# Three-head attention layer of a graph network: centring folded into the first head's weights, norm passes spread out, and unread bf16 products before each pair's matmuls

## The chip, the cores and the metric

The kernel runs on one core of one Trainium2 chip, as one launch. The metric is the device time of that launch in microseconds (us), the median of several executions. A core has a matrix engine (TensorE, "PE"; its weight loads are listed as "PEld"), a vector engine (VectorE, "DVE"), a scalar engine (ScalarE, "ACT"), a general engine that also issues the indirect DMAs here (GpSimd, "POOL") and SyncE ("SP"), which issues plain DMAs. Each engine works through its own instructions in order; they wait for one another through semaphores.

## What is computed

Four graph layers, one after the other, over 50,000 nodes of 64 features and 50,000 edges sorted by destination. The last one, cut from the reference, is the one that changes:

```python
def _transformer_conv(x, src, dst, edge_attr, Wq, bq, Wk, bk, Wv, bv, We, Wskip, bskip):
    q, k, v = x @ Wq.T + bq, x @ Wk.T + bk, x @ Wv.T + bv
    e = edge_attr @ We.T
    ke = k[src] + e
    logits = jnp.sum(q[dst] * ke, axis=-1) / jnp.sqrt(jnp.float32(d))
    m = jax.ops.segment_max(logits, dst, num_segments=n)
    ex = jnp.exp(logits - m[dst])
    alpha = ex / jax.ops.segment_sum(ex, dst, num_segments=n)[dst]
    out = jax.ops.segment_sum((v[src] + e) * alpha[:, None], dst, num_segments=n)
    return out + x @ Wskip.T + bskip

s = jnp.zeros((X.shape[0], D), X.dtype)
for i in range(K):                       # K = 3 heads
    out = _transformer_conv(X, src, dst, edge_attr, Wq[i], ...)
    s = _layer_norm(s + out, gamma[i], beta[i])
return jax.nn.relu(s)
```

Around it stands `x = _layernorm(x + layer(x))`. So each node passes four norms in this layer: one after each head, and a last one after the relu and the residual. Before the first of them, the sum is the first head's output alone.

## The kernel before, in words

`build` runs five stages one after the other on the path that this input takes: two passes of a Chebyshev layer (`window_cheb`), an edge filter (`window_filter`), a one-head attention (`attention`) and the three-head layer (`transformer`). The nodes are cut into 500 tiles of 100, and the edges of a tile fill at most 128 slots, so all sums over destinations are products with a 128 x 100 matrix of zeros and ones.

**The three-head layer, `transformer`.** The work is counted in steps (`st`). A pair is two tiles, a group is ten pairs (20 tiles), and there are 250 pairs in 25 groups. In step `st` the first half of the work is done for pair `st`, and the second half for pair `st - LB`, with `LB = 14`:

- POOL gathers the 64 source features of each edge, four tiles (a "quad") at a time, three quads ahead of use (`gather`, L2051).
- PE turns the quad (`turn_rows`, L2093), spreads the node features over the edges with the matrix `hotT` (`spread`, L2103 into `pD`), and multiplies the edge rows with the folded weights of all heads (`products`, L2112 into `pY`, 387 columns: keys against queries for three heads, and values of three heads). `pY` is two buffers, used in turn, so `products(p)` waits until VectorE has read pair `p - 2` (`s_prod`).
- ACT copies the values out (`copy_value`, L2197), DVE makes the logits (`dots`, L2299 and L2302).
- At the end of a group the logits are turned (`turn_logits`, L2146), DVE finds the maxima (`maxima`, L2307 to L2309), ACT takes the exponential (L2214), DVE the weights (`weights`, L2313 to L2318), and PE turns them back (`turn_alpha`, L2154).
- DVE weighs the values (`weigh`, L2327), PE sums over the edges and adds the skip product (`sums`, L2135 and L2136 into the single buffer `pO`), ACT copies the result to `o` (`copy_out`, L2210). `sums(p)` waits until that copy of pair `p - 1` is done (`s_Os`).
- A whole group, 100 x 1280 numbers at a time, then passes the four norms. A pass is: mean and subtraction on DVE (`centre`, L2346 to L2348), square on ACT (L2225), its mean on DVE (`variance`, L2353, L2354), the inverse root on ACT (L2230, L2232), a Newton step and the product on DVE (`normalise`, L2360 to L2365), and gamma and the next head's output, or gamma and beta, on POOL (`scale_and_add`, L2058 to L2066).
- DVE also makes the zero-one matrices: `hotT` (L2283) and `hot` (L2288), two of each per group.

What sets the order is the code's order inside each engine's step loop. For the norms that is `norm_at`: the centring of pass `i` of a group falls in step `CHAIN + 4 i` after the group's start, its variance one step later, `normalise` two and `scale_and_add` three steps later. So in some steps DVE does the centring of one group and the `normalise` of another.

**The filter stage, `window_filter`,** is not changed but for the form of one call. It calls `keep_busy` (L1343 to L1346): three bf16 products of 128 x 512 columns into a bank `pF` that nothing reads, at three places per batch of five tiles, nine in all.

## Time and profile before

| | us |
|---|---|
| median of three runs | 5497.77 |
| the three runs | 5484.13 to 5499.58 |
| the profiled execution, its own time | 5492.27 |
| its span, first to last instruction | 5486.9 |
| the profiled execution's other figures: PE busy | 4573.5 (83% of the span) |
| DVE busy | 3648.1 (66%) |
| POOL busy | 3138.4 (57%) |
| ACT busy | 1463.8 (27%) |
| stretch of the three-head layer from its first gathered rows on PE to the end | 3500 to 5486.9 |

The profile lists, for each line of the kernel and each engine, how long its instructions were busy, how long one took, and what the engine waited for just before. "PEclk", also called the granted clock, is the TensorE clock as a share of full speed: it stands at one of two levels, 1.2 GHz (0.50) and 2.4 GHz (1.00), and a figure between them is the mean over a stretch. Idle time of an engine is put down to whatever released it. A row of the timeline that merges several instructions ("x4") lasts from the start of the first to the end of the last, and since matmuls overlap, the time between two rows' starts is the better price. A 32-bit product is recorded as two matmuls, so "L2112 x4" is the two tiles of a pair.

### The profile page before, as it was taken

The page shows a single profiled execution, that of the slowest core. Times are in us where ns is not written, and L with a number is a line of the kernel's source. Part 1 is how long each engine was busy: PE and PEld are TensorE (multiplying, and loading weights), DVE is VectorE, ACT ScalarE, POOL GpSimd, SP SyncE. Part 2 cuts the span into 40 slices and gives each one's busy share as a digit, 9 for nine tenths or more (in the row PEclk, how much of TensorE's full clock was granted, in tenths as well). Part 3 has the DMA queues.
Part 4 walks back from the last instruction along what each step waited for, and adds up shares of the span by engine and source line. Part 5 has one row for each costly group of instructions (what it writes and reads, how often), then busy time and mean ns, then how long its engine had stood idle before and what let it go on. Part 6 is the DMA issues. An engine that isn't in the chain of part 4 may idle for free. (4 is left out here: it accounts for less than half of the span.)

```text
span 5486.9 us, 73233 instructions
## 1 busy us (share of the span) xinstructions
PE 4573.5 (83%) x20178; PEld 3653.0 (67%) x20253; DVE 3648.1 (66%) x10281; ACT 1463.8 (27%) x3457; POOL 3138.4 (57%) x2805
## 2 busy tenths in 40 slices
PE   7929999889998899999577777598888888888882
PEld 4518999788887566666476676376666666666662
DVE  8854444477777455555477777347777777777786
ACT  0001111111111344444233333222322223222221
POOL 0017777666665555555377776336655565656643
PEclk9965555555555677788555555555555555555555
DMA  4033444333333333344234433211111111111110
GB/s 99 0 111 79 86 87 88 77 79 79 80 79 70 79 82 83 81 87 87 65 88 94 96 96 78 54 30 36 40 32 34 40 35 39 35 33 38 36 24 12
DMA packets 776393, 348.91 MB, mean 64 GB/s; under 512 B 664079, under 2 KB 723179, under 8 KB 773639
## 3 DMA queue, kind: packets, MB, share of 16 engines
q1 hardware_dynamic: 441027, 197.74, 14.8%
q0 software_dynamic: 82112, 84.18, 7.9%
q10 hardware_dynamic: 253000, 64.01, 5.3%
q8 instruction: 109, 1.79, 0.1%
q14 instruction: 145, 1.19, 0.1%
HBM read 255.81 MB, written 89.86 MB: 63 GB/s over the span
## 5 line engine op out<-in xcount | busy, mean ns | idle before, releaser
L1111 POOL DMA_INDIRECT rows<-scaled,w_src x1000 | 955.1, 955 | 408.7 <-issue 302.0
L1435 POOL DMA_INDIRECT rows<-x,w_src x500 | 475.3, 951 | 401.5 <-DVEq L1562 255.8
L1695 POOL DMA_INDIRECT rows<-x,w_src x500 | 563.3, 1127 | 208.0 <-issue 151.4
L2112 PE MATMUL pY<-wyv,rowsT 67*128 67x387 f32 x1000 | 663.8, 815 | 0.0
L2051 POOL DMA_INDIRECT rows<-x,w_src x500 | 557.7, 1115 | 142.6 <-issue 141.4
L2058 POOL TENSOR_TENSOR cen<-cen,gamma 100x1280 f32<-100x1280 f32 x75 | 253.5, 3380 | 646.1 <-DVE cen L2365 646.0
L2135 PE MATMUL pO<-vw,hot 128*100 128x192 f32 x1000 | 427.6, 529 | 70.0 <-DVE vw L2327 63.5
L1257 PE MATMUL pA<-hot,rows 128*64 128x100 f32 x2000 | 380.8, 376 | 76.4 <-DVE hot L1306 62.4
L2299 DVE TENSOR_TENSOR prod<-pY,xd 128x390 f32<-128x390 f32 x250 | 140.4, 562 | 442.1 <-ACT value L2197 442.1
L2112 PEld LDWEIGHTS pY<-wyv,rowsT 67*128 67x128 f32 x1000 | 315.4, 321 | 151.8 <-issue 138.3
L2136 PE MATMUL pO<-ws,xT 65*100 65x192 f32 x1000 | 406.8, 508 | 0.0
L1257 PEld LDWEIGHTS pA<-hot,rows 128*64 128x64 f32 x2000 | 323.1, 224 | 105.3 <-issue 96.3
L1289 ACT ACTIVATE aT<-pA 64x500 f32<-64x500 f32 x200 | 116.2, 581 | 1013.2 <-PE pA L1257 1013.2
L1270 PE MATMUL pC<-wa,aT 64*100 64x64 f32 x2000 | 382.9, 375 | 0.0
L1266 PE MATMUL pB<-wx,xT 65*100 65x64 f32 x2000 | 361.9, 367 | 0.0
L1270 PEld LDWEIGHTS pC<-wa,aT 64*100 64x100 f32 x2000 | 345.4, 277 | 23.3
L1266 PEld LDWEIGHTS pB<-wx,xT 65*100 65x100 f32 x2000 | 357.0, 287 | 0.5 <-issue 0.5
L2103 PEld LDWEIGHTS pD<-xg,hotT 100*128 100x128 f32 x1000 | 247.3, 321 | 143.8 <-issue 142.5
L1306 DVE TENSOR_SCALAR hot<-iota_s,w_rel,w_weight 128x100 f32<-128x100 f32 x1000 | 273.6, 354 | 97.1 <-DVE y L1321 49.1
L1708 PE MATMUL pE<-er,hotT 100*128 100x1 f32 x1000 | 213.8, 345 | 125.5 <-DVE hotT L1816 125.5
L2135 PEld LDWEIGHTS pO<-vw,hot 128*100 128x100 f32 x1000 | 244.5, 274 | 102.2 <-DVE vw L2327 77.8
L1346 PE MATMUL pF<-busy 128*128 128x512 bf16 x825 | 291.3, 466 | 8.3 <-issue 5.7
(288 smaller groups left out, 9049.6 us busy)
## 6 DMA issues: line engine op xcount, KB each, us to landing
hotT<-rel_rows SPq DMA_DIRECT2D x100, 500.0 KB
stackT<-in_edge_T_dram SPq DMA_DIRECT2D x500, 56.0 KB
rows<-x,w_src POOLq DMA_INDIRECT x1500, 3.2
rows<-scaled,w_src POOLq DMA_INDIRECT x1000
xin<-in_x_dram ACTq DMA_DIRECT2D x100, 125.0 KB
hidden<-y SPq DMA_DIRECT2D x100, 125.0 KB
scaled<-y SPq DMA_DIRECT2D x100, 125.0 KB
xin<-hidden ACTq DMA_DIRECT2D x100, 125.0 KB
```

The source lines that it names most:

```text
L1111: pool.indirect_dma_start(self.rows[:, h, u, 0:D], None, self.table, bass.IndirectOffsetOnAxis(ap=self.k.w_src[:, t:t + 1].bitcast(U32), a ...
L1257: ins = pe.matmul(pA[h][:, u * S:(u + 1) * S], g.rows[:, h, u, :], hot[:, h, u, :], start=True, stop=True)
L1266: pe.matmul(pB[:, u * D:(u + 1) * D], xT[:, h, u * S:(u + 1) * S], wx[:, :], start=True, stop=True)
L1270: ins = pe.matmul(pC[:, u * D:(u + 1) * D], aT[:, h, u * S:(u + 1) * S], wa[:, :], start=True, stop=True)
L1306: ins = dve.tensor_scalar(hot[:, h, u, :], k.iota_s[:, :], k.w_rel[:, t], k.w_weight[:, t], ALU.is_equal, ALU.mult)
L1346: pe.matmul(bank[:, :], ones[:, 512:512 + K], ones[:, 0:512], start=True, stop=True)
L1435: pool.indirect_dma_start(rows[:, b % RB, u, :], None, x, bass.IndirectOffsetOnAxis(ap=k.w_src[:, t:t + 1].bitcast(U32), axis=0)).then_inc ...
L1695: pool.indirect_dma_start(rows[:, b % RB, u, :], None, x, bass.IndirectOffsetOnAxis(ap=k.w_src[:, t:t + 1].bitcast(U32), axis=0)).then_inc ...
L2051: pool.indirect_dma_start(rows[:, q % RQ, u, 0:D], None, x, bass.IndirectOffsetOnAxis(ap=k.w_src[:, t:t + 1].bitcast(U32), axis=0)).then_i ...
L2112: ins = pe.matmul(pY[p % 2][:, i, 0:Y3 + HD], rowsT[:, t // Q % 2, t % Q, :], wyv[:, :], start=True, stop=True)
L2135: pe.matmul(pO[:, i * HD:(i + 1) * HD], hot[:, p // UP % 2, t % UT, :], vw[:, p % 2, i, :], start=True, stop=False)
L2136: ins = pe.matmul(pO[:, i * HD:(i + 1) * HD], xT[:, t // Q % 2, t % Q, :], ws[:, :], start=False, stop=True)
```

## The change

It has six parts, all but the form of a call in `transformer`:

1. **Centring in the weights.** A new 64 x 64 matrix `centring`, the identity minus 1/64, takes the identity's place when the first head's value and skip weights are turned at the start. Head 0's output then comes out with its mean over the features already taken away, so the mean, its scaling and the subtraction of pass 0 (L2346 to L2348 on `o`) go: ACT squares `o` directly, and `normalise` reads `o`.
2. **Table of norm steps.** `norm_at` is replaced by `PIECES` and `due`: each piece of each pass has a step of its own, `means` and `centre` are separate pieces, and the passes stand 6, 5 and 6 steps apart instead of 4. `CHAIN` grows by one and the loop by four steps; the output's store moves with it.
3. **Order in a step on DVE.** `maxima` comes before `weigh` and `dots`, `weights` moves from the group's second step to its first, behind `dots`, and `normalise` comes before `dots`.
4. **Order in a step on ACT.** `exps` comes before `copy_value`.
5. **Unread products.** `keep_busy` with three bf16 products of 128 x 512 stands before each pair's `products`, into `pY[p % 2][:, 0, :]`, and before each pair's `sums`, into `pO`. Both banks are about to be overwritten, and both calls stand behind the waits that were there. `pO` has 128 partitions instead of 100 for that.
6. Two short instructions more on DVE at the start of the stage: `centring` and the ones that the unread products read.

```diff
-    CHAIN = LB + GP
+    CHAIN = LB + GP + 1
     Y3 = H * W
-    STEPS = PAIRS + LB + 20
+    STEPS = PAIRS + LB + 24
...
-        def norm_at(st, first):
-
-            g, n = divmod(st - CHAIN - first, GP)
-            found = []
-            for back in range(2):
-                if 0 <= g - back < NG:
-                    i, rest = divmod(n + back * GP, 4)
-                    if rest == 0 and i < H + 1:
-                        found.append((g - back, i))
-            return found
...
+        PIECES = {"mean": {1: 3, 2: 9, 3: 14}, "centre": {1: 4, 2: 10, 3: 16}, "square": {0: -1, 1: 4, 2: 10, 3: 16},
+                  "variance": {0: 0, 1: 6, 2: 11, 3: 17}, "scale": {0: 1, 1: 7, 2: 12, 3: 18}}
+
+        def due(what, st):
+
+            return [(g, i) for i, at in PIECES[what].items() for g, rest in [divmod(st - CHAIN - at, GP)] if rest == 0 and 0 <= g < NG]
...
+                        pe.wait_ge(s_c, 1)
+                        pe.matmul(pY[1][0:F3, 0, 0:D], nat[:, 0, 0:F3], centring[:, :], start=True, stop=True)
+                        pe.matmul(pO[0:W, 0:D], nat[:, 0, F3:F3 + W], centring[:, :], start=True, stop=True)
...
                     if p >= 2:
                         pe.wait_ge(s_prod, p - 1)
+                    keep_busy(pe, pY[p % 2][:, 0, :], busy, 3)
...
                     if p:
                         pe.wait_ge(s_Os, p)
+                    keep_busy(pe, pO[:, :], busy, 3)
...
+                    if n == 0 and 1 <= g <= NG:
+                        exps(g - 1)
                     if st < PAIRS:
                         copy_value(st)
                     if n_x(st) is not None:
                         copy_x(n_x(st))
-                    if n == 0 and 1 <= g <= NG:
-                        exps(g - 1)
...
-                    if 0 <= p + 1 < PAIRS:
-                        weigh(p + 1)
-                    if st < PAIRS:
-                        dots(st)
                     g, n = divmod(st, GP)
                     if n == 0 and 1 <= g <= NG:
                         maxima(g - 1)
-                    if n == 1 and 1 <= g <= NG:
+                    if 0 <= p + 1 < PAIRS:
+                        weigh(p + 1)
+                    for c, i in due("scale", st):
+                        normalise(c, i)
+                    if st < PAIRS:
+                        dots(st)
+                    if n == 0 and 1 <= g <= NG:
                         weights(g - 1)
-                    for c, i in norm_at(st, 0):
+                    for c, i in due("mean", st):
+                        means(c, i)
+                    for c, i in due("centre", st):
                         centre(c, i)
-                    for c, i in norm_at(st, 1):
+                    for c, i in due("variance", st):
                         variance(c, i)
-                    for c, i in norm_at(st, 2):
-                        normalise(c, i)
```

How the instructions stand in their queues, before and now. In these rows `vw` are the weighed values, `hot` and `hotT` the zero-one matrices, `top`, `full`, `ex`, `run` and `al` the steps of the softmax, `cen` the group in its norm, `tmp` and `rstd` its Newton step.

PE, one step in the middle of a group, before:

```order
L2103 MATMUL pD<-xg,hotT 128x65 x2
L2135 MATMUL pO<-vw,hot 100x192
L2136 MATMUL pO<-ws,xT 100x192
L2135 MATMUL pO<-vw,hot 100x192
L2136 MATMUL pO<-ws,xT 100x192
L2112 MATMUL pY<-wyv,rowsT 128x387 x2
```

PE, the same step with the change:

```order
L2105 MATMUL pD<-xg,hotT 128x65 x2
L1346 MATMUL pO<-busy 128x512 x3
L2139 MATMUL pO<-vw,hot 100x192
L2140 MATMUL pO<-ws,xT 100x192
L2139 MATMUL pO<-vw,hot 100x192
L2140 MATMUL pO<-ws,xT 100x192
L1346 MATMUL pY<-busy 128x512 x3
L2115 MATMUL pY<-wyv,rowsT 128x387 x2
```

Six products of 512 columns are added to the step, three in front of the sums and three in front of the wide products; nothing else on PE moves.

DVE, from the end of the maxima of a group on, before:

```order
L2309 TENSOR_TENSOR ex<-pX,full 60x128
L2360 TENSOR_TENSOR tmp<-rstd 100x20
L2361 TENSOR_TENSOR tmp<-tmp,ssq 100x20
L2362 TENSOR_SCALAR tmp<-tmp 100x20
L2363 TENSOR_TENSOR rstd<-rstd,tmp 100x20
L2365 TENSOR_TENSOR cen<-cen,rstd 100x1280
L2327 TENSOR_TENSOR vw<-value,alpha 128x192 x2
L2299 TENSOR_TENSOR prod<-pY,xd 128x390
L2302 TENSOR_REDUCE logits<-prod 128x2x3
L2313 SCALAR_TENSOR_TENSOR run<-cont,ex 60x128
L2314 SCALAR_TENSOR_TENSOR full<-pen,run 60x128
```

DVE, the same place with the change:

```order
L2321 TENSOR_TENSOR ex<-pX,full 60x128
L2339 TENSOR_TENSOR vw<-value,alpha 128x192 x2
L2311 TENSOR_TENSOR prod<-pY,xd 128x390
L2314 TENSOR_REDUCE logits<-prod 128x2x3
L2325 SCALAR_TENSOR_TENSOR run<-cont,ex 60x128
L2326 SCALAR_TENSOR_TENSOR full<-pen,run 60x128
L2327 RECIPROCAL top<-full 60x128
L2330 TENSOR_TENSOR al<-ex,top 60x128
L2339 TENSOR_TENSOR vw<-value,alpha 128x192 x2
```

Between the maxima and the weights there was a `normalise` and now there is none, and the weights stand one step earlier.

DVE, around the second `hot` matrix of a group, before:

```order
L2346 TENSOR_REDUCE mean<-sq 100x20
L2347 TENSOR_SCALAR mean<-mean 100x20
L2348 TENSOR_TENSOR cen<-sq,mean 100x1280
L2288 TENSOR_TENSOR hot<-iota_s,w_rel 128x1000
L2327 TENSOR_TENSOR vw<-value,alpha 128x192 x2
```

DVE, the same matrix with the change:

```order
L2375 TENSOR_TENSOR cen<-cen,rstd 100x1280
L2311 TENSOR_TENSOR prod<-pY,xd 128x390
L2314 TENSOR_REDUCE logits<-prod 128x2x3
L2300 TENSOR_TENSOR hot<-iota_s,w_rel 128x1000
L2339 TENSOR_TENSOR vw<-value,alpha 128x192 x2
```

The `hot` matrix followed a subtraction, and now it follows a `normalise` by one pair of `dots` instructions; that `normalise` is what releases `scale_and_add` on POOL.

## Rows read from the trace of the kernel before

**Rows 1.** The page: PE's granted clock in 40 slices, tenths of full speed.
```profile
PEclk9965555555555677788555555555555555555555
```

**Rows 2.** Stretches (20 groups, 23 groups, two of the end): us; busy PE, PEld, DVE, ACT, POOL; PEclk, DMA.
```profile
3753.30:5268.70 1515.40, 1316.41 (x4042) 1007.22 (x4041) 1157.69 (x1842) 447.26 (x1080) 913.66 (x620) 0.54 0.15 36
...
3609.10:5338.00 1728.90, 1504.10 (x4622) 1151.18 (x4621) 1306.63 (x2089) 510.17 (x1231) 1008.81 (x684) 0.54 0.15 35
5338.00:5405.90 67.90, 42.48 (x133) 33.29 (x131) 55.98 (x82) 15.96 (x34) 25.03 (x8) 0.50 0.07 15
5405.90:5486.90 81.00, 0.03 (x1) 0.00 (x0) 44.12 (x59) 10.47 (x19) 23.02 (x8) 0.50 0.06 13
```

**Rows 3.** Waits of DVE and of PE over the 20 groups: total us, times, longest.
```profile
DVE prod L2299 <- ACT value L2197: 320.7, 120, 5.0
...
PE pX L2154 <- DVE al L2318: 94.3, 20, 4.7
PE pD L2103 <- ACT xd L2191: 51.3, 30, 4.5
PE pO L2135 <- DVE vw L2327: 46.7, 47, 1.2
PE pX L2146 <- DVE logits L2302: 6.6, 20, 0.3
```

**Rows 4.** Timeline of PE in the layer at the lower clock: start, us, engine, line.
```profile
4852.83 2.79 PE L2112 MATMUL pY<-wyv,rowsT 67*128 67x387 f32 x4
4855.41 0.96 PE L2103 MATMUL pD<-xg,hotT 100*128 100x65 f32 x4
...
4858.78 2.79 PE L2112 MATMUL pY<-wyv,rowsT 67*128 67x387 f32 x4
```

**Rows 5.** Timeline of PE in the layer at the full clock, ending in a wait.
```profile
4841.64 1.46 PE L2112 MATMUL pY<-wyv,rowsT 67*128 67x387 f32 x4
4842.94 0.56 PE L2103 MATMUL pD<-xg,hotT 100*128 100x65 f32 x4
...
4844.67 1.46 PE L2112 MATMUL pY<-wyv,rowsT 67*128 67x387 f32 x4
...
4849.56 0.63 PE L2103 MATMUL pD<-xg,hotT 100*128 100x65 f32 x4 [2.65 <-ACT xd L2191]
```

**Rows 6.** Filter stage, busy time by stretch (two stretches, and the whole).
```profile
2033.00:2121.00 88.00, 82.20 (x506) 55.85 (x514) 53.90 (x217) 47.89 (x108) 56.83 (x61) 0.94 0.45 98
2122.00:2186.00 64.00, 62.54 (x254) 42.83 (x258) 26.31 (x107) 23.90 (x54) 27.48 (x30) 0.58 0.30 65
...
1879.00:2670.00 791.00, 754.40 (x3886) 511.93 (x3954) 413.77 (x1655) 368.11 (x835) 422.56 (x445) 0.78 0.37 81
```

**Rows 7.** Timeline of PE in the filter stage: unread products at either clock.
```profile
1998.67 1.49 PE L1346 MATMUL pF<-busy 128*128 128x512 bf16 x3
1999.95 1.38 PE L1471 MATMUL pH<-w,soft 65*128 65x64 f32 x6
...
2062.62 0.59 PE L1346 MATMUL pF<-busy 128*128 128x512 bf16 x2
2063.05 1.22 PE L1463 MATMUL pE<-we,stackT 128*128 128x64 f32 x10
```

**Rows 8.** Timeline of DVE: the centring of the first head's output.
```profile
4844.73 1.48 DVE L2346 TENSOR_REDUCE mean<-o 100x20 f32<-100x1280 f32 x1
...
4847.86 0.17 DVE L2360 TENSOR_TENSOR tmp<-rstd 100x20 f32<-100x20 f32 x1
```

**Rows 9.** Timeline: a `hot` matrix beside POOL's add; then one away from it.
```profile
4717.49 2.89 POOL L2061 TENSOR_TENSOR sq<-cen,o 100x1280 f32<-100x1280 f32 x1
4717.62 3.81 DVE L2288 TENSOR_TENSOR hot<-iota_s,w_rel 128x1000 f32<-128x1000 f32 x1 [0.18 <-PE pO L2136]
...
4836.14 1.19 DVE L2288 TENSOR_TENSOR hot<-iota_s,w_rel 128x1000 f32<-128x1000 f32 x1
```

**Rows 10.** POOL over the 20 groups, the line that it issues most.
```profile
L2051 POOL DMA_INDIRECT rows<-x,w_src x400 | 455.5, 1139 | 115.0 <-issue 114.4
```

More of the change, by code:

```diff
@@ L1345, in keep_busy @@
     for _ in range(n):
-        pe.matmul(bank[:, :], ones[:, 512:512 + K], ones[:, 0:512], start=True, stop=True)
+        pe.matmul(bank, ones[:, 512:512 + K], ones[:, 0:512], start=True, stop=True)
 def window_filter(k, x, out):
@@ L1485, in _ @@
                         filters(st)
-                        keep_busy(pe, pF, busy, 3)
+                        keep_busy(pe, pF[:, :], busy, 3)
                     if st + 1 < WB:
@@ L1490, in _ @@
                         sums(st - 1)
-                        keep_busy(pe, pF, busy, 3)
+                        keep_busy(pe, pF[:, :], busy, 3)
                     if st + 1 < WB:
                         features(st + 1)
-                        keep_busy(pe, pF, busy, 3)
+                        keep_busy(pe, pF[:, :], busy, 3)
             @block.scalar
@@ L1959, in transformer @@
         ws = sb(ctx, "ws", [W, HD])
+        centring = sb(ctx, "centring", [D, D])
+        busy = sb(ctx, "busy", [K, 512 + K], BF16)
         late = sb(ctx, "late", [W, H - 1, D])
@@ L2252, in _ @@
                         copy_x(n_x(st))
-                    if n == 0 and 1 <= g <= NG:
-                        exps(g - 1)
-                    for c, i in norm_at(st, 0):
+                    for c, i in due("square", st):
                         square(c, i)
-                    for c, i in norm_at(st, 1):
+                    for c, i in due("variance", st):
                         root(c, i)
-                    if (st - CHAIN) % GP == 5 and 0 <= (st - CHAIN - 15) // GP < NG and st >= CHAIN + 15:
-                        store((st - CHAIN - 15) // GP)
+                    if (st - CHAIN) % GP == 9 and 0 <= (st - CHAIN - 19) // GP < NG:
+                        store((st - CHAIN - 19) // GP)
             @block.vector
             def _(dve):
+                dve.tensor_scalar(centring[:, :], k.ident[0:D, 0:D], 1.0 / D, None, ALU.subtract).then_inc(s_c, 1)
                 dve.memset(rows[:, :, :, D + 2:F3], 1.0).then_inc(s_one, 1)
+                dve.memset(busy[:, :], 1.0).then_inc(s_c, 1)
                 dve.memset(xg[:, :, :, D:W], 1.0).then_inc(s_one, 1)
@@ L2363, in normalise @@
                     link(dve.tensor_tensor(r, r, t, ALU.mult))
+                    if i == 0 and g >= 2:
+                        dve.wait_ge(s_out, 16 * (g - 1))
+                    cur = cen[:, b, :, :] if i else o[:, b, :, 0:D]
                     done = s_norm if i < H else s_y
-                    dve.tensor_tensor(cen[:, b, :, :], cen[:, b, :, :], wide(r.unsqueeze(2), [S, GT, D]), ALU.mult).then_inc(done, 1)
+                    dve.tensor_tensor(cen[:, b, :, :], cur, wide(r.unsqueeze(2), [S, GT, D]), ALU.mult).then_inc(done, 1)
                 one_hots_T(0)
```

60 lines of the change are left out of this document (30 added, 30 removed).

## Prediction

> **What bounds the kernel now.** I read the page first. PE is busiest, but a share over four layers says little, so I took its clock line instead: from slice 20 on, where the one-head and the three-head layer run, the granted clock stands near 0.5 [rows 1]. Then I read busy time by stretch. Twenty groups of the three-head layer take 1515.4 us, so 75.8 us each; in them PE is busy 65.8 us and DVE 57.9 us a group [rows 2]. Then the waits: PE waits for DVE or ACT 198.9 us in 20 groups by its four lines, 9.9 us a group, and DVE waits for the values of PE's products 320.7 us, 16.0 us a group [rows 3]. So PE, at the lower of its two clock levels, sets the pace for most of the group, and DVE, in bursts of norm passes, for the rest. Neither has much room: a faster PE would be stopped by DVE soon. POOL is third, 913.7 us busy in the 20 groups [rows 2] and 115 us of gaps between its gathers [rows 10], 51.4 us a group.
>
> **What the clock is worth here.** The layer has a few short stretches at the full clock, so both prices stand in its own trace. At the low level the wide products of a pair take 2.58 us from start to start, and the spread and the sums behind them 3.37 [rows 4]. At the full level they take 1.30 and 1.73 [rows 5]. The ratio is 3.03 to 5.95, 0.51. PE's own work in a group is 75.8 - 9.9 = 65.9 us now, and would be 33.6 us at the full clock.
>
> **The change, part by part.**
>
> *Unread products.* Six a pair are 60 a group. At the low clock three take 1.28 us, 0.427 each; at the full clock two take 0.43, 0.215 each [rows 7]. They stand in PE's queue in front of the work, so nothing hides them on PE: 25.6 us a group at the low clock, 12.9 at the full one. PE then needs 91.5 us a group at the low clock and 46.5 at the full one. All hangs on which one is granted.
>
> *Which clock.* In the filter stage nine such products a batch stand among short 32-bit ones, and the clock alternates between long stretches: about 88 us at the full level and 64 at the low one, and the whole stage has 0.78, so the full level held 56% of the time [rows 6]. That row is the nearest, and I set the layer above it for two reasons. First, this layer reaches the full level now and then with no unread product at all: its mean is 0.54, 8% of the time at the full level [rows 2]. Second, it loses it again where PE stands still: after 4846.9 PE waits 2.65 us for ACT's `xd`, which waits for DVE [rows 5], and by 4852.83 the wide product takes 2.79 us again [rows 4]. With the change these stops become shorter, as below. I take 90% of the time at the full level; the bounds are 56%, as the filter stage has, and 100% above; 0 to 10%, about what the layer has now, is a rival.
>
> *Centring in the weights.* It takes three DVE instructions from each group: from 4844.73 to 4847.86 is 3.1 us, and 3.3 where the scaling instruction takes longer [rows 8]. While PE sets the pace it is worth nothing, at the full clock it counts in full: 3.1 us a group. At the start of the stage two small products take the place of two turns: nothing, once.
>
> *Norm passes placed singly, weights a step earlier.* It moves work on DVE and takes none away. What it removes is a stop: PE waits 4.7 us in each group for the weights before it can turn them [rows 3], and now they are done a step earlier, with one step of PE's work between. The other two waits come from DVE's bursts, up to 4.5 us, when a centring and a `normalise` fall in one step. These are the stops after which the clock falls, so the two parts help each other. `maxima` now waits on DVE for PE's turn of the logits with nothing in front of it; behind it on DVE are `weigh` and `dots`. PE's turn of the logits is short, and I take 0.7 us a group. `exps` before `copy_value` on ACT holds the values until the maxima are done, which DVE does before it wants those values: nothing. POOL gets 12.5 us of norm work in two neighbouring steps, with gathers three quads ahead as cover; with 51.4 us a group it fits under 60. The store's later place is behind nothing.
>
> *A cost on DVE.* A `hot` matrix takes 1.19 us alone, and 3.81 us if POOL's add has started 0.13 us before [rows 9]. Now one of the two in a group is slow. With the change both follow closely behind a `normalise`, which releases POOL's multiply and add, so both may be slow: up to 2.6 us more a group, and I take all of it. The Trainium skill ("SBUF — State Buffer", section "Who interferes with whom") gives the reason: a VectorE instruction with two SBUF inputs and a GpSimd one that reads SBUF share one port pair, and the later one blocks for the whole of the earlier. The trace agrees: 3.81 us is about the rest of POOL's 2.89 us and the 1.19 us.
>
> *Ends.* The last 13 steps have no wide products and are set by DVE, 56.0 of 67.9 us busy, and the 81 us behind the last PE work are a chain of norm passes [rows 2]. Now the passes are further apart, so one more pass of the last group but one is left for the end; DVE is busy 44 of the 81 us, so most of it fits into gaps. I take +5 for it, -5 for the centring in these parts, -5 for the first group; nothing for the two added instructions.
>
> **The sum.** DVE's time without that wait is 75.8 - 16.0 = 59.8 us a group; less 3.1, plus 2.6, makes 59.3; with the 0.7 us of waiting, 60.0. At the full clock PE needs 46.5 and POOL 51.4, so **DVE is the bound: 60.0 us a group**. At the low clock PE is: 91.5 and 1 for what is left of the waits, 92.5. With 90% of the time at the full level a group takes 1/(0.9/60 + 0.1/92.5) = 62.2 us. The 23 groups from 3609.1 to 5338.0 took 1728.9 us [rows 2]; 23 x 62.2 = 1431, which is 298 less. With the ends 303 less: the span goes from 5486.9 to 5184. The profiled execution stood 5.4 us above its span and 5.5 us under the median of the runs, so the time is about **5190 us**.
>
> **Rivals.**
>
> *B: the clock alternates as in the filter stage.* With 56% at the full level: 1/(0.56/60 + 0.44/92.5) = 71.0 us a group, 96 us less, and the ends: 5390 us. For it: the same trick, measured in this kernel, was only half effective there [rows 6]. Against it: there the products between them are short, and PE has no need of DVE's bursts.
>
> *C: the clock stays low, and the time ends above before.* Place: the two `keep_busy` calls of each pair. Price: 25.6 us of PE time a group with nothing in return but 9 us of shorter waits, so 92.5 us a group, 399 us more, and about 18 us in the first 14 steps, where there are three a pair (14 x 1.28): some 5910 us. The point from which it decides is where 1/(s/60 + (1 - s)/92.5) equals 75.8: s = 0.41, a mean clock of 0.70. Below that share the kernel gets slower. [...]
>
> *D: the port collisions multiply.* POOL has five instructions of about 3 us on each group's norms, and DVE has many with two inputs; in a shorter group they meet more often. If four more than now meet, 10.4 us instead of 2.6: 67.8 us at the full clock, 69.7 with 10% at the low one, 127 less, and the ends: 5360 us. Against it: now only one of POOL's five holds up a `hot` matrix.
>
> *E: DVE's waits stay.* The full clock comes, but the chain from DVE over PE and ACT back to DVE keeps its 16 us of waits: 59.3 + 16.0 = 75.3 a group, no gain at all, 5490 us. Against it: these waits are for products that take half as long.
>
> **Chances and range.** The forecast 0.63, B 0.16, C 0.12, D 0.05, E 0.04. A measurement of this kernel can tell about 0.3% from no change, 16 us. The forecast, B and D are faster, and C is slower; E is mostly no change: faster 0.83, same 0.04, slower 0.13. Lowest of the forecast's own case: the full clock all the time and no second collision, 57.4 us a group, gives 1320 us for the 23 groups, 409 less: 5080. Highest: 75% at the full level, 65.8 us, 216 less: 5270. The range takes in B and D above, and leaves C and E out: 5080 to 5420.
>
> **What would show it.** In the changed profile: a granted clock of about 0.95 from slice 26 on; 1500 more bf16 products, most at the mean duration of full clock, as the two in 0.59 us; the group at 60 to 63 us; DVE over 90% busy in the layer and PE's waits on DVE in place of DVE's on ACT's values; the wait for `al` gone; both `hot` matrices at 3.8 us. A clock under 0.70 there makes the forecast wrong; so does a group over 66 us at the full clock, and then the largest wait of DVE tells whether it is D or E. Should `hot` keep its 1.19 us once a group, that term was wrong and the group shorter by 2.6.

## The result, and the profile after

The changed kernel takes **5429.42 us** (median of four runs, 5415.55 to 5450.71) against 5494.66 for the kernel before in the same comparison (four runs): a ratio of 0.990, 95% interval 0.987 to 0.993. It ends 65 us (1.2%) earlier where 303 us were forecast, and 9 us above the range. The profiled execution took 5429.56 us, with a span of 5424.6.

The page's clock line:

```profile
PEclk9965555555555588777755555598888888988885
```

The full clock came: 0.8 to 0.9 in the slices of the three-head layer but the last, against 0.5 in [rows 1]. Stretches as in [rows 2] (us; busy PE, PEld, DVE, ACT, POOL; granted clock, DMA): 20 groups with norms, and one group before the norms begin:

```profile
3779.70:5281.00 1501.30, 1102.26 (x5247) 777.59 (x5246) 1186.01 (x1789) 444.99 (x1080) 863.30 (x595) 0.87 0.15 35
...
3581.60:3631.20 49.60, 49.00 (x268) 36.15 (x267) 32.30 (x62) 17.09 (x43) 25.71 (x24) 1.00 0.19 43
```

A group still takes 1501.3 / 20 = 75.1 us, against 75.8. PE is busy 55.1 us of it and DVE 59.3, so neither fills it. The starts of the first instruction of `maxima`, one a group, cut the layer up (minimum, median and maximum duration in ns, then first and last start). Before:

```profile
L2307 DVE TENSOR_TENSOR_SCAN top<-pen,pX x25: 399/400/403, 3547.3 to 5338.0; 60x128 f32<-60x128 f32 x25
```

After:

```profile
L2319 DVE TENSOR_TENSOR_SCAN top<-pen,pX x25: 404/412/414, 3540.6 to 5276.9; 60x128 f32<-60x128 f32 x25
```

From the first to the last of them is 1790.7 us before and 1736.3 after, 54.4 less; I call this **the layer** below. By the starts in between, its first three groups, in which the norms have not begun or just do, give 42.4 of the 54.4 (206.0 to 163.6 us), and the other 21 give 12.0. The 42.4 are not the products' doing alone. The clock of the first three groups differs between kernels that are alike there: before has a mean of 0.52 in them, and e12 below, which is before with one buffer more, has 0.61 and takes 184.9 us; e3, the changed kernel without the unread products, has 0.70 and takes 165.6. Where the norm passes run, almost nothing comes.

**Waits over the 20 groups** (total us, times, longest), to be read against [rows 3]:

```profile
DVE prod L2311 <- ACT value L2201: 203.6, 88, 5.2
...
PE pD L2105 <- issue: 162.5, 19, 9.1
PE pO L1346 <- DVE vw L2339: 160.5, 32, 7.1
...
DVE top L2319 <- PE pX L2150: 83.9, 20, 4.8
PE pD L2105 <- ACT xd L2195: 44.7, 62, 0.8
```

DVE's wait for the values fell from 320.7 to 203.6 us and the wait for `al` is gone. Two others took their place. PE waits for `vw` 8.0 us a group. And once a group it waits 8 to 9 us in front of `spread` for "issue", that is, for nothing that the waits can name; DVE then waits 4.2 us for the turned logits behind it.

**What `spread` waits for** stands in the timeline of the end of a group (start, us, engine, line; in brackets the idle time before):

```profile
4596.91 1.48 DVE L2348 SCALAR_TENSOR_TENSOR sq<-cen,xg 100x1280 f32<-100x1280 f32 x1
4598.48 0.30 SPq L2027 DMA_DIRECT2D xg<-x  x1
...
4605.02 1.09 PE L2105 MATMUL pD<-xg,hotT 100*128 100x65 f32 x4 [8.96 <-issue]
...
4606.36 0.41 DVE L2319 TENSOR_TENSOR_SCAN top<-pen,pX 60x128 f32<-60x128 f32 x1 [4.60 <-PE pX L2150]
...
4608.04 0.84 PE L2140 MATMUL pO<-ws,xT 65*100 65x192 f32 x2
...
4612.80 0.56 DVE L2311 TENSOR_TENSOR prod<-pY,xd 128x390 f32<-128x390 f32 x1 [4.73 <-ACT value L2201]
```

The node features `xg` have four buffers, one a group. SP loads group `G` into the buffer of group `G - 4` once that group's residual (L2348, the first piece of pass 3) has read it. `norm_at` put this pass in step 10G - 4; the new table puts it in step 10G - 1, the last before `spread(10G)`. So the load is issued when its data are due, and PE gets them 6.5 us later. SP's own waits say it too. Before, then after:

```profile
SPq L2030 <- DVEq L2345: 407.5, 20, 21.5
```

```profile
SPq L2027 <- DVEq L2349: 837.5, 19, 44.2
```

And PE comes back at the low clock: its sum products take 0.84 us at 4608.04, and 0.49 at 4614.10.

**The collisions of DVE with POOL** did not multiply so much as move. DVE's groups over the 20 groups (count, busy us, mean ns), before:

```profile
L2327 DVE TENSOR_TENSOR vw<-value,alpha 128x192 f32<-128x192 f32 x400 | 125.0, 353 | 0.0
L2288 DVE TENSOR_TENSOR hot<-iota_s,w_rel 128x1000 f32<-128x1000 f32 x40 | 99.9, 2497 | 3.7 <-PE pO L2136 3.7
L2314 DVE TENSOR_TENSOR_SCAN full<-pen,run 60x128 f32<-60x128 f32 x20 | 58.4, 2919 | 0.7
...
L2313 DVE TENSOR_TENSOR_SCAN run<-cont,ex 60x128 f32<-60x128 f32 x20 | 20.8, 1041 | 0.0
L2360 DVE TENSOR_TENSOR tmp<-rstd 100x20 f32<-100x20 f32 x80 | 13.5, 169 | 0.0
```

After:

```profile
L2339 DVE TENSOR_TENSOR vw<-value,alpha 128x192 f32<-128x192 f32 x403 | 178.7, 483 | 1.8 <-DVE mean L2351 0.3 <-issue 0.2
L2367 DVE TENSOR_TENSOR tmp<-rstd 100x20 f32<-100x20 f32 x80 | 121.5, 1519 | 0.0
L2300 DVE TENSOR_TENSOR hot<-iota_s,w_rel 128x1000 f32<-128x1000 f32 x40 | 84.4, 2110 | 0.0
...
L2326 DVE TENSOR_TENSOR_SCAN full<-pen,run 60x128 f32<-60x128 f32 x21 | 8.7, 416 | 0.7
...
L2325 DVE TENSOR_TENSOR_SCAN run<-cont,ex 60x128 f32<-60x128 f32 x21 | 8.5, 406 | 0.3 <-ACT ex L2218 0.3
```

The softmax scans now run at 0.41 us. The first Newton instruction of a norm, 100 x 20 numbers, takes 1.52 us in the mean instead of 0.17, and in two of a group's four cases it is one that starts beside POOL's add:

```profile
4650.85 4.02 POOL L2058 TENSOR_TENSOR sq<-cen,o 100x1280 f32<-100x1280 f32 x1
...
4652.05 2.86 DVE L2367 TENSOR_TENSOR tmp<-rstd 100x20 f32<-100x20 f32 x1
```

A group gains 2.5 + 0.6 us on the scans and 0.8 on `hot`, and loses 5.4 on the Newton instruction and 2.6 on `vw`: 4.1 us more, where 2.6 were forecast.

### The profile page after: what moved, and what is told of

Read it like the earlier page. It is cut to its first block and busy times, and to the rows that moved or that the text cites. A ratio compares the mean times of both kernels' runs of the same rounds, so it can differ in the third digit from the quotient of the medians.

```text
span 5424.6 us, 76310 instructions
## 1 busy us (share of the span) xinstructions
PE 4304.9 (79%) x21755; PEld 3364.0 (62%) x21755; DVE 3672.6 (68%) x10208; ACT 1460.0 (27%) x3457; POOL 3121.8 (58%) x2805
## 5 line engine op out<-in xcount | busy, mean ns | idle before, releaser
L2055 POOL TENSOR_TENSOR cen<-cen,gamma 100x1280 f32<-100x1280 f32 x75 | 217.3, 2897 | 641.4 <-DVE cen L2375 641.4
L1257 PE MATMUL pA<-hot,rows 128*64 128x100 f32 x2000 | 380.2, 376 | 75.2 <-DVE hot L1306 61.3
L1346 PE MATMUL pO<-busy 128*128 128x512 bf16 x750 | 236.0, 429 | 227.2 <-DVE vw L2339 189.7
L2115 PE MATMUL pY<-wyv,rowsT 67*128 67x387 f32 x1000 | 369.4, 491 | 0.0
L2105 PE MATMUL pD<-xg,hotT 100*128 100x65 f32 x1000 | 157.1, 282 | 228.7 <-issue 179.2
L2105 PEld LDWEIGHTS pD<-xg,hotT 100*128 100x128 f32 x1000 | 146.3, 202 | 289.7 <-issue 235.4
L1346 PE MATMUL pF<-busy 128*128 128x512 bf16 x900 | 315.0, 469 | 0.0
L1314 DVE TENSOR_TENSOR z<-pC,w_dinv 100x320 f32<-100x320 f32 x200 | 97.9, 490 | 278.0 <-PE pC L1270 277.3
L2140 PE MATMUL pO<-ws,xT 65*100 65x192 f32 x1000 | 285.5, 371 | 0.0
```

Of the source, the lines that this page charges most:

```text
L1257: ins = pe.matmul(pA[h][:, u * S:(u + 1) * S], g.rows[:, h, u, :], hot[:, h, u, :], start=True, stop=True)
L1346: pe.matmul(bank, ones[:, 512:512 + K], ones[:, 0:512], start=True, stop=True)
L2105: ins = pe.matmul(pD[:, i * W:(i + 1) * W], hotT[:, p // UP % 2, t % UT * K:(t % UT + 1) * K], xg[:, p // GP % XG, t % GT, :], start=True, ...
L2115: ins = pe.matmul(pY[p % 2][:, i, 0:Y3 + HD], rowsT[:, t // Q % 2, t % Q, :], wyv[:, :], start=True, stop=True)
L2140: ins = pe.matmul(pO[0:S, i * HD:(i + 1) * HD], xT[:, t // Q % 2, t % Q, :], ws[:, :], start=False, stop=True)
```

## The experiments

Times are medians and ratios to the kernel before in the same batch. Batches differ: the kernel before stood between 5458 and 5495 us in them. e1 to e4 are one batch, e5 to e8, e9 to e12, e13 to e15, and e16 with e17 the others. The kernel "five buffers" was measured in two of them (e1 and e17): 5325 and 5371 us, with ratios of 0.971 and 0.981, each outside the interval of the other. So the intervals leave out what differs between batches, and across batches a difference of 1% can be chance. The layer of its two profiled executions is 1659.3 and 1659.1 us; the 29 us between these two lay in the unchanged stages ahead. No other kernel has two profiles, and the first three groups vary by some 20 us with the clock, as said above. "Late groups", the last 21 of the layer's 24, mean of one, leave those three out, and are the column to compare.

| kernel | us | ratio (95%) | layer | late groups |
|---|---|---|---|---|
| before | 5494.66 | 1 | 1790.7 | 75.5 |
| after | 5429.42 | 0.990 (0.987 to 0.993) | 1736.3 | 74.9 |
| e1_five_buffers: after, five `xg` | 5325.47 | 0.971 (0.967 to 0.974) | 1659.3 | 71.5 |
| e2_products_alone: before, products | 5523.89 | 1.009 (1.004 to 1.013) | 1832.4 | 78.1 |
| e3_no_products: after without | 5456.15 | 0.996 (0.993 to 0.999) | 1791.3 | 77.4 |
| e4_no_products_five_buffers | 5340.57 | 0.974 (0.971 to 0.977) | 1664.1 | 70.3 |
| e5_five_buffers_spaced: other table | 5349.75 | 0.980 (0.972 to 0.988) | 1654.9 | 71.7 |
| e6_no_products_spaced | 5370.16 | 0.983 (0.974 to 0.992) | 1703.5 | 72.0 |
| e7_one_place: three products a pair | 5338.79 | 0.981 (0.972 to 0.989) | 1658.6 | 71.7 |
| e8_centring_alone: before, centring | 5449.27 | 0.998 (0.994 to 1.002) | 1770.2 | 74.5 |
| e9_twelve_products: twelve a pair | 5358.43 | 0.978 (0.975 to 0.981) | 1688.0 | 71.5 |
| e10_small_gpsimd: little POOL work | 5007.18 | 0.917 (0.912 to 0.923) | 1351.8 | 57.5 |
| e11_small_gpsimd_no_products | 5099.17 | 0.930 (0.926 to 0.935) | 1456.3 | 62.3 |
| e12_before_five_buffers | 5441.22 | 0.998 (0.994 to 1.002) | 1764.2 | 75.2 |
| e13_two_ahead: e1, PE's lead longer | 5304.17 | 0.972 (0.966 to 0.978) | 1622.1 | 70.1 |
| e14_normalise_behind_dots: e1, order | 5304.52 | 0.972 (0.966 to 0.979) | 1607.6 | 69.0 |
| e15_two_ahead_no_products | 5367.22 | 0.985 (0.978 to 0.992) | 1666.5 | 71.5 |
| e16_both: e13 and e14 | 5342.32 | 0.977 (0.972 to 0.981) | 1664.3 | 71.9 |
| e17_five_buffers_again | 5370.85 | 0.981 (0.976 to 0.987) | 1659.1 | 71.5 |

**The late load.** A fifth buffer, with a semaphore of its own, in after (e1), in after without the products (e4), and in before as the control (e12); e3 is after without the products.

```diff
-    RQ, VP, XG = 3, 16, 4
+    RQ, VP, XG = 3, 16, 5
```

> The changed kernel with five buffers for the node features instead of four (XG 5), nothing else. Theory W: the residual, which frees a buffer, now comes in the last step before the next group's spread, so the load of the node features lands late and PE stands still about 9 us in each group, after which the clock falls. Then here the 9 us stop is gone, the granted clock in the layer is over 0.93 instead of 0.87, a group takes 63 to 66 us instead of 75, and the time is 5180 to 5240 us. Theory V: VectorE sets the group (59.3 us busy in it, with its collisions with GpSimd), and the stop only fills time in which PE would wait for VectorE anyway. Then a group still takes over 72 us, and the time is over 5370 us.

> The changed kernel without the unread products. PE's own work is 66 us a group at the low clock. Theory W: the stop for the load adds 5 to 9 us to it: a group takes 73 to 77 us, granted clock about 0.54 in the layer, and the time is 5440 to 5530 us. Theory V: the new order alone gives most of the gain, as VectorE has 3.1 us a group less to do and the wait for the weights is gone: group under 72 us, time below 5420 us.

> The changed kernel without the unread products and with five buffers. Theory W: with the late load gone, PE at the low clock is the bound and hardly waits: group 68 to 70 us, time 5350 to 5400 us, so the late load costs about 5 us a group even here. Theory V: no difference from the run without products and with four buffers beyond 0.3%.

> The kernel before with five buffers, as a control. The residual stands there three steps before the next group's spread and the load of the node features is in time, so the ratio to before is 0.997 to 1.003. If five buffers help here too, the late load is not a matter of the change.

With the buffer the wait for "issue" is gone from PE's waits, and the layer falls by 77.0 us (1736.3 to 1659.3), 72 of them in the late groups. That lies between the two theories. Without the products the same wait is there too, as 16 waits in a stretch of 1200 us:

```profile
PE pD L2105 <- issue: 126.4, 16, 8.5
```

and the buffer takes 127 us from the layer (1791.3 to 1664.1), and 7.1 us from a late group. In before it changes nothing that the times can tell. So the late load is the new table's doing, whatever the clock, and it is a part of what was missing, not all: e1 stands at 71.5 us a group, not at 62.2.

The same runs show what the rest of the change is worth once the load is in time. From e12 to e4, the centring, the new table and the new order without any unread product, a late group falls from 75.2 to 70.3 us and the layer by 100 us. e1, which has the products too, stands at 71.5.

The 20 groups of e1 (busy times and clock, then DVE's and PE's waits):

```profile
3755.40:5185.80 1430.40, 1121.00 (x5221) 786.16 (x5221) 1178.98 (x1780) 439.56 (x1079) 869.33 (x598) 0.88 0.16 37
```

```profile
DVE prod L2311 <- ACT value L2201: 219.8, 80, 3.7
...
PE pO L1346 <- DVE vw L2339: 174.0, 40, 7.1
PE pD L2105 <- ACT xd L2195: 95.3, 82, 2.5
```

PE is busy 56.1 us a group and DVE 58.9. DVE waits 11.0 us for PE's values, and PE 13.5 us for DVE, in turn.

**The unread products.** e2 puts them alone into the kernel before. e7 leaves three of six in e1 (none before `sums`), e9 makes them twelve.

```diff
+                    keep_busy(pe, pY[p % 2][:, 0, :], busy, 3)
...
+                    keep_busy(pe, pO[:, :], busy, 3)
```

> The kernel before with the six unread products of each pair alone; no centring in the weights, the old order. Theory W: the clock rises by the products alone, and the buffer is freed three steps early as before, so no stop for the load. PE's stops behind the norm bursts and the wait for the weights (4.7 us) stay, so the clock falls once or twice a group: granted clock 0.80 to 0.90, group 66 to 70 us, time 5290 to 5390 us, below the changed kernel's 5429. Rival: the old order's stops keep the clock low (below 0.70), and the time is over 5497 us.

> Five buffers, unread products only in front of the wide products, three a pair instead of six. Theory: the share of the full clock grows with the number of products; with three it falls from 0.88 to 0.70 to 0.80, while PE has 6.5 us less to do at the full clock. The time is then within 40 us of the 5325 us of six. Rival: three are enough, the clock stays over 0.85, and the time falls below 5300 us.

> Five buffers and twelve unread products a pair instead of six. Theory L: PE can run only one step ahead of VectorE, so a group is the sum over its steps of the longer of the two engines' steps, not the longer of their two sums; a light step costs PE's time, a heavy one VectorE's. PE's own step grows from 4.7 to 6.0 us at the full clock, so the steps get longer even where the clock no longer falls: granted clock over 0.93, group 68 to 76 us, time 5270 to 5420 us, no faster than the 5325 us of six. Rival: with the clock up all the time VectorE is the bound at 60 us a group, as the prediction had it, and the time is under 5200 us.

Alone they raise the clock to 0.83 and do not shorten the kernel: it takes 0.9% more, a late group 78.1 us instead of 75.5, and the layer 42 us more. Group and time had been expected at 66 to 70 us and under 5390. DVE's wait for the values stays, and PE's for `al` grows to 7.4 us a group (stretch of 1200 us of e2: busy times and clock, then waits):

```profile
3800.00:5000.00 1200.00, 908.73 (x4003) 636.58 (x4001) 881.20 (x1412) 339.09 (x828) 699.59 (x474) 0.83 0.15 35
```

```profile
DVE prod L2303 <- ACT value L2200: 274.0, 76, 6.7
...
PE pX L2157 <- DVE al L2322: 111.5, 15, 7.4
PE pD L2104 <- ACT xd L2194: 104.4, 61, 3.3
```

In the order of after, while the load is late, they gain 2.5 us in a late group (77.4 to 74.9, e3 to after) and 55 us of the layer. With five buffers they gain nothing there: e4, without them, has late groups of 70.3 us and e1 has 71.5. That e1's layer is 5 us shorter all the same comes from its first three groups (188.5 to 158.5 us). Three a pair do as well as six: e7's layer is 1658.6, with a clock of 0.76 in the late groups. e9 puts the forecast to the test, which had the group at 60 us once the clock is up:

```profile
3786.00:5214.80 1428.80, 1280.39 (x6418) 851.37 (x6418) 1178.78 (x1775) 440.57 (x1076) 884.87 (x596) 0.95 0.16 37
```

A clock of 0.95, and the group is 71.4 us, as with 0.88. DVE is busy 58.9 us of it and PE 64.0, so neither sum makes the length. But PE has 8.0 us more to do than in e1, so the run does not tell what the full clock would bring by itself. What the three runs do show is that the group does not follow the clock: late groups of 71.7 (e7), 71.5 (e1) and 71.5 us (e9) with 0.76, 0.88 and 0.95.

**Centring alone** (e8: the centring part of the diff, in before).

> The kernel before with the centring in the first head's weights alone. VectorE has 3.1 us a group less to do, in the bursts behind which PE stands. If PE is the bound for most of the group: 0 to 3 us a group less, time 5400 to 5500 us on this clock of comparison, ratio to before 0.987 to 1.000. Rival: the shorter burst moves GpSimd's work onto other VectorE instructions and the time rises over that of before.

The layer is 20 us shorter and a late group 0.9 us; the time can't be told from that of before. DVE is busy 55.5 us a group, 2.4 less than before, so more than half of what DVE saves does not reach the group at that clock.

**Other places for the passes** (e5 on e1, e6 on e4), against the collisions of the Newton instruction:

```diff
-        PIECES = {"mean": {1: 3, 2: 9, 3: 14}, ...
-                  "variance": {0: 0, 1: 6, 2: 11, 3: 17}, "scale": {0: 1, 1: 7, 2: 12, 3: 18}}
+        PIECES = {"mean": {1: 3, 2: 8, 3: 15}, ...
+                  "variance": {0: 0, 1: 5, 2: 11, 3: 17}, "scale": {0: 1, 1: 6, 2: 13, 3: 18}}
```

> The changed kernel with five buffers and another table of steps, in which the four scale pieces stand at least two steps apart (group steps 6, 8, 1 and 3 instead of 6, 7, 2 and 3). Theory P: once the load is in time, what holds the group at 71.7 us is the port shared by VectorE and GpSimd: two first Newton steps, a hot matrix and a weigh take 2.9 to 3.3 us each behind GpSimd's adds, some 10 us a group, and PE's stops of up to 7 us follow them and lower the clock. Then here the first Newton step has a mean under 0.8 us instead of 1.54, VectorE is busy 51 to 55 us a group, and a group takes 62 to 68 us: time 5130 to 5260 us. Rival: the chain from PE over ACT to VectorE and back sets it; the collisions then only fill waits, the group stays over 70 us and the time over 5290 us.

> The same table and five buffers without the unread products. PE at the low clock needs 66 us a group. Theory P with PE as the bound: group 67 to 70 us, as without the new table or up to 3 us less: time 5290 to 5345 us. If the products are what makes the spaced table worth anything, the run with them is at least 60 us faster than this one; if not, the two are within 30 us.

The table freed the Newton instruction, and nothing came of it: e5's layer is that of e1 (1654.9 against 1659.3), and e6's is 39 us longer than e4's, where no change or a gain had been expected. DVE's groups in e5, over 20 groups:

```profile
L2295 DVE TENSOR_SCALAR hotT<-hotT,part 100x1280 f32<-100x1280 f32 x39 | 87.0, 2230 | 0.0
L2300 DVE TENSOR_TENSOR hot<-iota_s,w_rel 128x1000 f32<-128x1000 f32 x40 | 48.0, 1200 | 62.3 <-PE pO L2140 62.3
L2367 DVE TENSOR_TENSOR tmp<-rstd 100x20 f32<-100x20 f32 x80 | 13.9, 174 | 0.0
```

The Newton instruction is back at 0.17 us and both `hot` at 1.20; `hotT`, 0.88 us in e1, takes 2.23, and `hot` now waits 3.1 us a group for PE. DVE is busy 58.6 us a group, against 58.9 in e1 and the 51 to 55 that were expected, and the group is 71.7 us. POOL's six norm instructions take 20.7 us of a group in e1; in each of the tables tried, something of DVE's met them.

**Little work on POOL.** e10 is e1, and e11 is e4, with gamma, beta and the addition of the next head's output made for one of a group's 20 tiles only; that part of the result is left out.

```diff
-                    c, t = cen[:, g % 2, :, :], sq[:, g % 2, :, :]
+                    c, t = cen[:, g % 2, 0:1, :], sq[:, g % 2, 0:1, :]
...
-                    pool.tensor_tensor(c, c, wide(gamma[:, i, :].unsqueeze(1), [S, GT, D]), ALU.mult).then_inc(s_gam, 1)
+                    pool.tensor_tensor(c, c, wide(gamma[:, i, :].unsqueeze(1), [S, 1, D]), ALU.mult).then_inc(s_gam, 1)
```

> Five buffers, six products, and GpSimd's gamma, add and beta on 1 of the 20 tiles of a group only, so they take a few hundred ns instead of 3 us: this leaves out that part of the computation. VectorE's two-input instructions then find the port free. Theory P: VectorE is busy 49 to 51 us a group instead of 59, PE's stops of 7 us shrink, and the group falls from 71.7 to 60 to 66 us: time 5080 to 5240 us. Rival: as in the run with the spaced table, the group stays at 71.7 us (5310 to 5340 us), because light steps cost PE's time whatever VectorE saves.

> The same without the unread products (the same part of the computation left out). PE at the low clock needs 66 us a group. Group 67 to 69 us, time 5270 to 5320 us. If the products are worth their time once VectorE is light, the run with them is over 50 us faster than this one.

This is the one edit that takes the group below 60 us. Its 20 groups, then DVE's groups, then waits:

```profile
3702.10:4852.20 1150.10, 1016.78 (x5221) 726.68 (x5221) 977.72 (x1780) 435.29 (x1079) 511.17 (x599) 0.96 0.21 46
```

```profile
L2339 DVE TENSOR_TENSOR vw<-value,alpha 128x192 f32<-128x192 f32 x400 | 125.4, 354 | 1.9 <-DVE mean L2351 0.4 <-issue 0.2
L2300 DVE TENSOR_TENSOR hot<-iota_s,w_rel 128x1000 f32<-128x1000 f32 x40 | 47.7, 1192 | 0.3 <-PE pO L2140 0.3
...
L2367 DVE TENSOR_TENSOR tmp<-rstd 100x20 f32<-100x20 f32 x80 | 14.0, 175 | 0.0
```

```profile
DVE prod L2311 <- ACT value L2201: 140.5, 120, 3.4
...
PE pD L2105 <- ACT xd L2195: 93.6, 81, 2.8
```

DVE's work is the same, instruction for instruction, yet it is busy 48.9 us a group and not 58.9: 10.0 us of e1's busy time hung on POOL's norm work. The group is 14.0 us shorter, so 4 us more went with it; PE's wait for `vw`, 8.7 us in e1, is gone, and DVE's for the values is 7.0 instead of 11.0. And here the products pay: e11, without them, has a layer 104 us longer and late groups of 62.3 us against 57.5. Both groups are shorter than expected; e11's clock stands at 0.63, not near 0.54, so PE did not need the 66 us that had been taken for it. This is what the Trainium skill ("SBUF — State Buffer", section "Who interferes with whom") describes as VectorE and GpSimd blocking one another on a shared port; the run gives a price for it. It doesn't separate the blocking from the shorter latency of POOL's steps, though no wait of DVE for POOL stands among e1's.

**How far PE may lead, and the place of `normalise`.** In e1 a value is weighed one pair ahead of its sums, so PE can run one step ahead of DVE. e13 makes it two: three `vw` buffers, and sums and norms a step later against the products. e14 is e1 with `normalise` behind `dots`, as in before; e15 is e13 without products; e16 is both.

```diff
-    LB = 14
+    LB = 15
...
-                    if 0 <= p + 1 < PAIRS:
-                        weigh(p + 1)
+                    if 0 <= p + 2 < PAIRS:
+                        weigh(p + 2)
```

> e1 with the weighed values made two pairs ahead of their sums instead of one (three vw buffers, sums, norms and hot one step later against the products, VectorE's own order kept but for that shift, value ring 15). If the group is the sum over steps of the slower engine, because PE can lead by one step only, PE's waits for vw (8.8 us a group in e1) shrink and so do VectorE's waits for the values: group 66 to 69 us, time 5220 to 5280. If VectorE's bursts beside GpSimd hold it by themselves, or the group locks to the clock's pattern, the group stays at 71.7, time 5325 to 5340. If the second pY buffer is the real limit, PE's wait moves from vw to pY and the group stays within 1 us of 71.7.

> e1 with normalise behind dots in VectorE's step, as in the kernel before; nothing else. If the order in a step is worth something by letting PE go on earlier, then putting dots first frees pY about 3 us earlier in four steps of ten: group 69 to 71 us, time 5260 to 5310, since nothing on PE waits for normalise. If the change's order was needed to keep the norm chain in time, slower: over 73 us a group, 5370 or more. If neither, 71.7 and 5325 to 5340.

> e13 without the six unread products (against e4 as e13 stands against e1). With the clock at about 0.57, PE has 56 to 60 us of work a group and VectorE 59. If PE's lead is the limit: group 64 to 68, time 5240 to 5300, and it gains as much on e4 as e13 on e1. If the low clock makes PE the bound here, less than 20 us of gain on e4 (5340).

> e13 and e14 together: weighed values two pairs ahead, and normalise behind dots. If the two gains are separate and add, the group is 65 to 66.5 us and the time 5230 to 5270, below e13 and e14. If they are one and the same slack (both only give PE back the time of a DVE burst), the group is 67 to 69 and the time 5280 to 5305. If the norm passes meet GpSimd more in the new places, 70 or more.

> The kernel of e1 again: 71.7 us a group and a ratio to before of 0.97, so 5300 to 5330 by this batch's own before. It is there so that e16 can be compared in one batch: if it stands within 0.3% of e13 and e14, then neither extra lead nor the place of normalise moves the time.

In e13 PE's wait for `vw` is gone, and one for the spread features has grown from 95.3 us to 253.8 in 20 groups:

```profile
PE pD L2105 <- ACT xd L2195: 253.8, 81, 7.9
```

ACT's copy into `xd` waits until DVE's `dots` of two pairs before is done, as do the products themselves. So the lead is now limited by the two buffers of `xd` and `pY`; the group fell by 1.4 us, less than expected, and its collisions had moved as well (a scan of the maxima from 0.42 to 2.72 us, `hot` from 2.11 to 1.23). In e14 the collisions are fewer (the Newton instruction 0.92 us, DVE busy 56.6 us a group) and the layer is the shortest of all kernels that compute the whole result; its groups took 65.2 to 68.4 us from the fourth to the 18th and 68.9 to 74.4 in the last six. The two edits don't add: e16 has 71.9, though its DVE is busy only 56.0 us a group; its wait for the values is 13.4 us. So DVE's busy time alone does not set the length either. In e15, without the products, the second step of lead brings nothing (a layer of 1666.5 against 1664.1 in e4). By the times e1, e13 and e14 can't be told apart, and e4, without products, is within 0.3% of e1 in the same batch. e1, e13 and e14 have 0.971 or 0.972 of before against 0.990 for the changed kernel; with e17's 0.981, outside what was expected of it, their advantage is 1 to 2%.

## Why the prediction was off, by its own steps

**Right.** The clock: the products lifted the mean from 0.54 (e3) to 0.87. The wait for `al` is gone. POOL fits. At the full clock with light DVE work PE needs 49.6 us a group, where the sum had 46.5. DVE is busy 59.3 us a group, the figure of the sum, but that is luck: the sum started from 59.8 us, which is 1.9 more than DVE was busy, and put the collisions at 2.6 us where they cost 4.1. The first three groups gave 42 us where the text had "-5 for the first group"; without any unread product e12 is 21 us shorter than before in these groups, and e3 is 40.

**The step that failed first: "The store's later place is behind nothing"**, and with it the whole reading of the table of norm steps. I followed the queue of the one DMA that the diff shows, and not the other that hangs on a moved piece: SP's load of `xg`, released by the residual. It had 4 steps of slack, and the move took 3 of them. It cost 77 us of the layer, and with it came DVE's wait for the turned logits, 4.2 us a group where 0.7 were forecast; in e1 that wait is gone.

**The step that failed for good: "DVE is the bound: 60.0 us a group".** It rests on "DVE's time without that wait is 75.8 - 16.0 = 59.8": the whole of DVE's wait for the values was put at nothing. Of the 16.0 us a group, 10.2 stayed in the changed kernel and 11.0 in e1, where PE waits 13.5 us for DVE as well. I took the larger of two sums over a group, but DVE's work in a step is uneven. Five of the ten steps of one group of e1, each from one pair of `vw` to the next (columns as in [rows 2]):

```profile
4426.50:4429.82 3.32, 2.65 (x8) 1.85 (x9) 3.22 (x7) 0.54 (x2) 2.51 (x3) 0.56 0.86 181
4429.82:4437.48 7.66, 7.66 (x41) 5.60 (x40) 4.71 (x7) 2.64 (x4) 4.46 (x6) 0.97 0.20 45
...
4444.15:4453.65 9.50, 5.11 (x27) 3.71 (x26) 9.33 (x11) 3.01 (x8) 7.14 (x3) 1.00 0.16 56
4453.65:4459.69 6.04, 2.68 (x8) 1.88 (x9) 5.94 (x7) 0.00 (x0) 5.28 (x5) 0.54 0.03 5
4459.69:4470.53 10.84, 8.80 (x43) 5.91 (x41) 7.25 (x11) 2.34 (x4) 8.78 (x10) 0.94 0.13 24
```

PE at the full clock needs 5.0 us for a step (49.6 / 10), and it can't get ahead by more than a step or two. DVE's steps take 3.2 to 9.3 us. In the heavy ones PE stands (busy 5.11 of 9.50, then 2.68 of 6.04), it comes back at the low level of the clock (0.54, and 0.56 in the first row), and DVE then waits for it (7.25 of 10.84, 4.71 of 7.66). This is nearly rival E, "DVE's waits stay", with 75.3 us a group, which I gave 0.04 because "these waits are for products that take half as long". They do, but the products come after a stop.

The unevenness by itself is not the length, though. Taking in each of the ten steps the larger of DVE's busy time and PE's 5.0 us gives 62.5 us (5.0, 5.4, 6.7, 6.4, 5.0, 5.0, 6.5, 9.3, 5.9 and 7.3), and the group took 71.7. The other 9 us are in the waits behind a stop, and no run divides them: e9 raised the clock but also PE's work, and e13, meant to show the lead alone, moved the limit to another buffer and the collisions with it. That the alternation of stops makes the length is my reading of these waits, not shown; how the 71.5 us divide stays open.

**The clock's share, "90% of the time at the full level".** A mean of 0.87 is 74% of the time at the full level (0.5 + 0.74 x 0.5). By my own formula that is 66.0 us a group instead of 62.2, 87 us in 23 groups, but by e7, e1 and e9, whose groups are alike at 0.76, 0.88 and 0.95, the group did not follow it.

**The cost on DVE, "up to 2.6 us more a group".** The net was 4.1, and from other instructions than `hot`: only one of the two is slow, at 3.03 us, and the rest is on the Newton step and `vw`, with the scans freed. Rival D counts five such instructions on POOL; there are six (three with gamma, two adds, one with beta). I had looked for collisions at `hot` alone, and [rows 9] was not the only place: the scan at 2.92 us in the kernel before was one too. Rival D named the mechanism; what it lacked is that blocking was in my 59.8 us from the start: 3.1 us on the scans and 2.6 on `hot`, which I had counted as DVE's own work. e10 shows that with all of it gone, and POOL's steps shorter, the group is 14 us shorter.

**Ends.** From the last maxima to the end: 149.0 us before, 147.7 after, where +5 was forecast less some of the -5 for the centring; a wash, as it turned out. The last line of the sum has a slip: 5184 with 5.4 and 5.5 added is 5195, not 5190.

## What to carry to other kernels

When a step is moved, list every semaphore that it increments, and for each the DMA that it releases and when that data are due: a ring of buffers has as much slack as the step that frees one leaves, and the waits show a missed one only as "issue". A bound from two engines' sums can be reached only if buffers let one run ahead over the unevenness of the other; otherwise add up the larger of the two step by step, and take even that as the least (62.5 of 71.7 us here). A wait of one engine for another may not be put at nothing because the other gets faster. And before paying for a faster TensorE, subtract from VectorE's busy time what is blocking beside GpSimd: shifting it about in e5 changed nothing, and taking it away made the unread products worth 4.8 us a group (e11 to e10) where they had been worth nothing (e4 to e1).

## What was not expected of the hardware

Several kernels fall into a fixed beat. Half groups of e1, four in a row:

```profile
4397.70:4433.00 35.30, 29.35 (x132) 20.71 (x133) 27.00 (x49) 13.21 (x32) 17.94 (x13) 0.85 0.23 52
4433.00:4469.40 36.40, 26.89 (x133) 18.77 (x131) 32.00 (x41) 8.81 (x23) 25.71 (x19) 0.91 0.10 25
4469.40:4504.70 35.30, 29.34 (x132) 20.72 (x133) 27.02 (x49) 13.22 (x32) 17.95 (x13) 0.85 0.24 52
4504.70:4541.10 36.40, 26.91 (x133) 18.73 (x130) 31.98 (x42) 8.80 (x23) 27.11 (x19) 0.91 0.11 26
```

The first and third, and the second and fourth, have the same granted clock, and the same busy times of PE, DVE and ACT within 0.03 us. The group is 71.7 us nearly throughout in e1 and again in e17; e5, e7 and e9, which differ in their PE work or in their table, have the same mean within 0.3 us. So does e15, without products: 71.6 us in most groups. Others vary, as before does with 74.3 to 77.0 us in its late groups but the last. Why kernels with different work on PE should share one length no run settles; that the clock's changes hold them at it is spoken against by e7 and e9, with the clock at 0.76 and 0.95.

The other surprise is how small an instruction the blocking can catch: 100 x 20 numbers, 0.17 us alone, took 2.86 us beside POOL's add.
